# Top-k threshold with four counts and eight candidates, later far flag, alternating strips

**Trace summary.** One profiled execution on the slowest core, in us unless ns is written; L12 is line 12 of the kernel. 1 busy time (PEld: TensorE's weight loads), 2 busy tenths in 40 slices (PEclk: granted clock), 3 DMA queues, 4 the chain that ended last, 5 costly groups with the idle time before them and its releaser, 6 DMA issues. The chain is left out here.

```text
span 4147.8 us, 72696 instructions
## 1 busy us (share of the span) xinstructions
PE 3176.8 (77%) x23504; PEld 2501.4 (60%) x23504; DVE 3166.2 (76%) x8248; ACT 2606.4 (63%) x5852; POOL 1758.7 (42%) x4119
## 2 busy tenths in 40 slices
PE   2478887777767778887777888778876688877787
PEld 1356666566656666665655666656664566666666
DVE  5677889996468888989347788899925878899961
ACT  0566678765466667777346677677735667776751
POOL 2654444432455444343245544443324544544320
PEclk8567778767777777777767787777876687887787
DMA  3000000000000000000000000000000000000000
GB/s 112 1 1 4 4 4 4 1 3 5 4 4 2 4 4 4 4 3 1 6 4 4 4 4 2 4 4 3 3 7 4 1 4 4 4 3 2 3 3 3
DMA packets 23933, 25.07 MB, mean 6 GB/s; under 512 B 6278, under 2 KB 22679, under 8 KB 23450
## 3 DMA queue, kind: packets, MB, share of 16 engines
q1 hardware_dynamic: 13198, 12.11, 1.0%
q10 hardware_dynamic: 10252, 7.39, 0.6%
HBM read 15.30 MB, written 4.19 MB: 5 GB/s over the span
## 5 line engine op out<-in xcount | busy, mean ns | idle before, releaser
L940 ACT ACTIVATE signs<-scores,limit 128x384 bf16<-128x384 f32 (+7 forms) x1024 | 792.2, 774 | 162.9 <-POOL limit L1088 83.6
L1087 POOL TENSOR_SCALAR limit<-sums,step_size,next_limit 128x1 f32<-128x1 f32 x512 | 200.9, 392 | 1476.9 <-ACT signs L940 1475.4
L1266 DVE MAX8 tops<-rest 128x8 f32<-128x384 f32 (+7 forms) x1024 | 779.6, 761 | 36.4 <-DVE rest L1259 1.2
L948 ACT ACTIVATE probs<-ring 128x512 f32<-128x512 f32 (+3 forms) x768 | 376.2, 490 | 383.5 <-PE ring L699 354.6
L698 PE MATMUL ring<-qT,kT 128*128 128x128 bf16 x2304 | 411.1, 256 | 148.0 <-ACT oT L897 88.9
L940 ACT ACTIVATE signs<-scores,first_limit 128x512 bf16<-128x512 f32 (+7 forms) x512 | 396.8, 775 | 107.1 <-ACT probs L948 95.8
L1259 DVE SCALAR_TENSOR_TENSOR rest<-scores,limit 128x512 f32<-128x512 f32 (+7 forms) x512 | 420.6, 822 | 12.8 <-DVE X L1350 2.0
L1221 DVE TENSOR_SCALAR_CACHE_REDUCE scores<-sring 128x512 f32<-128x512 f32 (+3 forms) x768 | 399.6, 543 | 36.1 <-PE sring L672 35.3
L699 PE MATMUL ring<-identb,drop 128*128 128x128 bf16 x2304 | 411.0, 256 | 0.0
L698 PEld LDWEIGHTS ring<-qT,kT 128*128 128x128 bf16 x2304 | 272.4, 119 | 213.7 <-issue 146.2
L819 PE MATMUL ring<-xgT,w 128*128 128x128 f32 x2048 | 383.6, 312 | 2.8 <-ACT unsentT L897 2.6
(11 more groups left out here) (194 smaller groups left out, 7407.5 us busy)
## 6 DMA issues: line engine op xcount, KB each, us to landing
w<-in_W ACTq DMA_DIRECT2D x2, 2048.0 KB, 11.2
X<-in_x SPq DMA_DIRECT2D x32, 128.0 KB, 2.1
out<-X SPq DMA_DIRECT2D x32, 128.0 KB, 1.7
down_rows<-in_W_con ACTq DMA_DIRECT2D x1, 1024.0 KB, 6.1
up_rows<-in_W_expT SPq DMA_DIRECT2D x1, 1024.0 KB, 11.5
w_qkv<-in_WqkvT SPq DMA_DIRECT2D x1, 768.0 KB
down_tree<-in_down_tree ACTq DMA_DIRECT2D x1, 512.0 KB
up_tree<-in_up_tree SPq DMA_DIRECT2D x1, 512.0 KB
```

The lines of the kernel that those rows point to most:

```text
L940: nc.scalar.activation(signs[:, 0:width], scores[:, n % NS, 0:width], ACT.Sign, bias=at, scale=-1.0, accum_out=sums[:, n % NR, j:j + 1]).t ...
L948: nc.scalar.activation(probs[:, ex[0] % NP, 0:cw], ps[:, 0:cw], ACT.Exp, scale=1.0 / SCALE)\
L1266: nc.vector.max(tops[:, i:i + 8], left).then_inc(s["dve_step"], 1)
```

**Starting point.**

| what | value |
|---|---|
| median of 3 runs | 4144.58 us (4139.34 to 4145.34) |
| the profiled execution, its own time | 4149.56 us |
| its span | 4147.8 us |
| TensorE matmul busy | 3176.8 us (77%) |
| VectorE busy | 3166.2 us (76%) |
| ScalarE busy | 2606.4 us (63%) |
| GpSimd busy | 1758.7 us (42%) |
| mean granted TensorE clock | 0.755 |

**Reference program.**

```python
scores = jnp.where(tril, scores * jnp.exp(log_decay), -jnp.inf)
attn = jax.nn.softmax(scores, axis=-1)
kk = max(1, math.ceil(0.0487 * N))          # 50 of 1024
vals, _ = jax.lax.top_k(attn, kk)
attn = attn * (attn >= vals[..., -1:])
attn = attn / jnp.maximum(attn.sum(-1, keepdims=True), 1e-09)
out = jnp.einsum('bhij,bjhd->bihd', attn, v)
...
# layer 1: causal linear attention
kv_cumsum = jnp.cumsum(jnp.einsum('blhe,blhf->blhef', k, v), axis=1)
num = jnp.einsum('blhe,blhef->blhf', q, kv_cumsum)
den = jnp.einsum('blhe,blhe->blh', q, jnp.cumsum(k, axis=1))[..., None] + FEAT_EPS
```

**Modification.** Four counts in place of three: a fourth step, a fourth set of limits (`correct` keeps three bases and advances them), and a window of 8 in place of 16, so `select` has one MAX8 and no MATCH_REPLACE8; a row is far at more than 3.75 ranks off, before 7.75. ScalarE makes four counts in a slot, of two heads. The far flag is summed and fetched after the stages of the slot unless these hold certain uses of the dring banks (`flag_first`). The eight products of stages 10 and 11 are issued in the order a, b, a, b of the two strips of 16 rows, each strip with its own bank; before, four of the one strip, then four of the other.

```diff
@@ constants @@
-COUNTS = 3
-STEPS = (1.0, 0.5)
-WINDOW = 16
+COUNTS = 4
+STEPS = (1.0, 0.5, 0.4)
+WINDOW = 8
 AIM = TOPK - 0.5 - WINDOW / 2
 REACH = WINDOW / 2 - 0.5
 FAR = (REACH + 0.25) ** 2
@@ counts_in @@
-            return [(head, j) for head, j in ((n + 3, half), (n + 2, 2) if half == 0 else (None, 2))
-                    if head is not None and 0 <= head < HEADS]
+            return [(head, j) for head, j in ((n + 3, half), (n + 2, 2 + half)) if 0 <= head < HEADS]
@@ part @@
+            def flag_first(n):
+
+                return any(r in (12, 23) for r, _ in stages_at(n, own, older)) or any(q == 1 for q, _ in qstages_at(n, own))
@@ TensorE, stages 10 and 11 @@
-                            for a in ((0, 1) if r == 10 else (2, 3)):
-                                ps = dbank()
-                                at = slice(a * PAD, a * PAD + DH)
-                                for g in range(NG):
+                            pair = (0, 1) if r == 10 else (2, 3)
+                            banks = [dbank() for a in pair]
+                            for g in range(NG):
+                                for a, ps in zip(pair, banks):
+                                    at = slice(a * PAD, a * PAD + DH)
                                     last = nc.tensor.matmul(ps[:, g * P:(g + 1) * P], kT1[at, g, :], qT1[at, g, :], start=True, stop=True)
-                                last.then_inc(s["dfilled"], 1)
+                                    if g == NG - 1:
+                                        last.then_inc(s["dfilled"], 1)
@@ TensorE, order of a slot @@
-                        if own and 0 <= n + 1 < HEADS:
+                        if own and 0 <= n + 1 < HEADS and flag_first(n):
                             count_far(n + 1)
...
+                        if own and 0 <= n + 1 < HEADS and not flag_first(n):
+                            count_far(n + 1)
@@ GpSimd, correct @@
                         if j == 0:
-                            nc.gpsimd.tensor_scalar(limit[:, r, 1:2], at, step, next_limit[:, t % 2, 1, h:h + 1], ALU.mult, ALU.add)
-                            nc.gpsimd.tensor_scalar(limit[:, r, 0:1], at, step, next_limit[:, t % 2, 0, h:h + 1], ALU.mult, ALU.add)\
+                            nexts = [next_limit[:, t % 2, i, h:h + 1] for i in range(3)]
+                            nc.gpsimd.tensor_scalar(limit[:, r, 0:1], at, step, nexts[0], ALU.mult, ALU.add).then_inc(s["limit_set"], 1)
+                            nc.gpsimd.tensor_scalar(limit[:, r, 3:4], at, step, nexts[1], ALU.mult, ALU.add)
+                            nc.gpsimd.tensor_scalar(limit[:, r, 4:5], at, step, nexts[2], ALU.mult, ALU.add).then_inc(s["pool_step"], 1)
+                        elif j == 1:
+                            nc.gpsimd.tensor_scalar(limit[:, r, 1:2], at, step, limit[:, r, 3:4], ALU.mult, ALU.add)\
                               .then_inc(s["limit_set"], 1)
-                        elif j == 1:
-                            nc.gpsimd.tensor_scalar(limit[:, r, 2:3], at, step, limit[:, r, 1:2], ALU.mult, ALU.add)\
+                            nc.gpsimd.tensor_scalar(limit[:, r, 5:6], at, step, limit[:, r, 4:5], ALU.mult, ALU.add)\
+                              .then_inc(s["pool_step"], 1)
+                        elif j == 2:
+                            nc.gpsimd.tensor_scalar(limit[:, r, 2:3], at, step, limit[:, r, 5:6], ALU.mult, ALU.add)\
                               .then_inc(s["limit_set"], 1)
@@ VectorE, order of a slot @@
-                        if own and 0 <= n < HEADS:
+                        if own and 0 <= n < HEADS and flag_first(n - 1):
                             fetch_far(n)
...
+                        if own and 0 <= n < HEADS and not flag_first(n - 1):
+                            fetch_far(n)
                         if own and 0 <= n < HEADS:
                             select(n)
```

More of the change, by code:

```diff
@@ L490, in batch_blocks @@
         first_limit = sb("first_limit", [P, 2, H])
-        next_limit = sb("next_limit", [P, 2, 2, H])
+        next_limit = sb("next_limit", [P, 2, COUNTS - 1, H])
         scores = sb("scores", [P, NS, N])
@@ L496, in batch_blocks @@
         sums = sb("sums", [P, NR, COUNTS])
-        limit = sb("limit", [P, NR, 3])
+        limit = sb("limit", [P, NR, 6])
         rank = sb("rank_at", [P, NR])
@@ L934, in count @@
                             act.wait_ge(s["limit_set"], counted_upto(n, j - 1))
-                            at = limit[:, n % NR, (None, 0, 2)[j]:][:, 0:1]
+                            at = limit[:, n % NR, j - 1:j]
                         if counts[0] >= 1:
@@ L1066, in qstage @@
                             last = first_limit[:, half, :]
-                            for i in range(2):
+                            for i in range(COUNTS - 1):
                                 link(nc.gpsimd.tensor_scalar(spread[:, :], step[:, i, :], -aim(t), 1.0, ALU.mult, ALU.mult))
@@ L1070, in qstage @@
                                 last = next_limit[:, half, i, :]
-                                if i == 0:
+                                if i < COUNTS - 2:
                                     link(ins)
@@ L1078, in aim @@
                         return (t + 1) * P - 2 * AIM
+                    bases = {}
                     def correct(n, j):
@@ L1084, in correct @@
                         at = sums[:, r, j:j + 1]
-                        step = step_size[:, t % 2, min(j, 1), h:h + 1]
+                        if j > 0 and j < COUNTS - 1:
+                            pool.wait_ge(s["pool_step"], bases[n, j - 1])
+                        if j < COUNTS - 1:
+                            step = step_size[:, t % 2, j, h:h + 1]
                         if j == 0:
-                            nc.gpsimd.tensor_scalar(limit[:, r, 1:2], at, step, next_limit[:, t % 2, 1, h:h + 1], ALU.mult, ALU.add)
-                            nc.gpsimd.tensor_scalar(limit[:, r, 0:1], at, step, next_limit[:, t % 2, 0, h:h + 1], ALU.mult, ALU.add)\
+                            nexts = [next_limit[:, t % 2, i, h:h + 1] for i in range(3)]
[4 more added lines that the diff above has]
+                            nc.gpsimd.tensor_scalar(limit[:, r, 1:2], at, step, limit[:, r, 3:4], ALU.mult, ALU.add)\
                               .then_inc(s["limit_set"], 1)
-                        elif j == 1:
-                            nc.gpsimd.tensor_scalar(limit[:, r, 2:3], at, step, limit[:, r, 1:2], ALU.mult, ALU.add)\
+                            nc.gpsimd.tensor_scalar(limit[:, r, 5:6], at, step, limit[:, r, 4:5], ALU.mult, ALU.add)\
+                              .then_inc(s["pool_step"], 1)
+                        elif j == 2:
+                            nc.gpsimd.tensor_scalar(limit[:, r, 2:3], at, step, limit[:, r, 5:6], ALU.mult, ALU.add)\
                               .then_inc(s["limit_set"], 1)
@@ L1096, in correct @@
                               .then_inc(s["limit_set"], 1)
+                        if j < 2:
+                            steps[0] += 1
+                            bases[n, j] = steps[0]
                     def negate(n):
```

**Estimate beforehand.** No engine fills the kernel; VectorE is fullest in wide stretches, waits between engines bound narrow ones. A 165 us gain gave 4145 - 165 = 3980 us, the strips' gain and bank delays about cancelling; range 3850 to 4115 us.

**After the run.** Change in run time: +12.2%.

The changed kernel takes 4652.6 us (median of 4 runs, 4644.92 to 4655.88) against 4144.96 us for the kernel before beside it. The ratio is 1.1223, 95% interval 1.1203 to 1.1243: 508 us slower. The prediction was 3980 us.

A forecast was written before the change was run, and what follows sets the result against it.

The forecast's parts named there:

- the fourth count: One more count per head on ScalarE, 492 us over 512 heads, raising ScalarE to about 3,100 us, level with TensorE.
- VectorE's relief: Selection on VectorE: one MAX8 and the MATCH_REPLACE8 dropped from 512 heads, 770 us less work, leaving about 2,400 us.
- the wide stretches: Stretches with wide score tiles, VectorE fullest at 114.99 of 125 us; fullest engine to have 108 us after.
- the 165 us of the prediction: Whole span: net gain of about 4%, from 6% where it is wide and 1 to 3% elsewhere.
- ScalarE's longer slots also hold up the banks that TensorE waits for: Banks between ScalarE and TensorE: a loss of about as much as the 10 to 20 us gained by alternated products.
- the strips: Linear attention's 1024 alternated products, 206.4 us, may overlap between two strips of rows; gain of 10 to 20 us.
- the middle stretch: Mid-batch 125 us stretch: fullest engine to have about 105 us, ScalarE and TensorE level, in place of VectorE's 111.89 us.
- far from full: GpSimd, which takes the extra corrections; the forecast gave them no cost.
- the strongest way to the other side: Repeated selections on VectorE, about 10 us per tile; 22 of 512 would cost 220 us, giving about 4200 us.
- the chance of 0.13: Whole kernel: chance given to a slower result, against 0.83 for faster and 0.04 for within 0.2%.

**Why the prediction was wrong.**

The prediction was 3980 us; the changed kernel took 4652.6 us. The main cause is the fourth count with what it brings, 438 us: 245 us for its time on ScalarE alone, and 193 us for the later place of the last count and GpSimd's further corrections. The second cause is the repeated selections, 256 us. VectorE's relief gives back 180 us. From the runs, in the order in which the change can be built up:

| step | us | what it adds |
|---|---|---|
| kernel before | 4150 | |
| window of 8, nothing flagged | 3970.5 | -180 |
| and an idle fourth count on ScalarE | 4215.7 | +245 |
| and four real counts: last limit and flag two counts later, GpSimd's corrections (and the alternated strips) | 4408.6 | +193 |
| and the flag late | 4396.7 | -12 |
| and 34 repeated tiles (the change) | 4652.6 | +256 |

**VectorE's relief.** The prediction said that VectorE bounds the wide stretches, so that 770 us less work on it shortens them. With the window of 8 alone, and no tile repeated, the kernel took 3970.5 us, 180 us less than before (ratio 0.9562), and 14 wide heads of the second batch took 110.2 us instead of 119.7 us, from the masking pass of the first to that of the head behind the last. The direction was right. That the 165 us of the prediction lie so near 180 us is luck: they were what should be left after the fourth count. The prediction's rule, the busy time of the fullest engine, gives more for the relief by itself: in the wide stretch TensorE would be the fullest with 98.41 us in place of VectorE's 114.99 us, 14% less, and those heads took 8% less.

**The fourth count: the step that failed.** The prediction let ScalarE's added 492 us count only where they made ScalarE the fullest engine ("the fullest engine then has about 105 us"). It did name the mechanism, "ScalarE's longer slots also hold up the banks that TensorE waits for", but put only 10 to 20 us on it, as much as the strips were to bring. The runs showed 245 us for the count on ScalarE alone, against a gain of 165 us that was to be left after it. Counts in a slot stand on ScalarE between the exponentials and the copies that empty the ring banks TensorE waits for. An idle fourth count, read by nobody, took the kernel from 3970.5 to 4215.7 us, 245 us for 431 us of busy time, with ScalarE 65% busy before it. All of TensorE's waits for ScalarE together went from 548.7 to 787.7 us. Busy shares hid this: in the middle stretch the changed kernel's fullest engine has 104.79 us of busy time, as reckoned, in a stretch of 144 us. The Trainium skill, page "Perfetto Trace Analysis", section "Identifying the Most-Contended Engine", says to take the engine with the highest occupancy and improve it first. The case agrees: relieving VectorE, the fullest engine of the wide stretches, gained 180 us. What the case does not bear out is the reverse, on which the prediction's sum rested: that work given to an engine that is not the fullest costs next to nothing.

**The place of the last count: left out of the prediction.** The last count of a head moved from second to last in the slot, by about two counts. Its rank makes the flag, and TensorE multiplies the flag in the next slot, in its fixed order, ahead of the stages where the flag is early. With the idle count in the kernel and this order alone changed, and the same work on every engine, the time went from 4215.7 to 4390.8 us, and TensorE's wait in front of the flag's product from 151.1 to 364.3 us. That the 175 us pass through this wait is not shown: with four real counts and no repeats, summing the flag after the stages cut the wait from 372.6 to 205.2 us and the time only from 4408.6 to 4396.7 us. The order also holds GpSimd longer, and with it the parts that VectorE waits for (77.0 to 127.3 us). GpSimd's three further operations and its wait for the fourth count, added to the idle count without the later place, cost 74 us (4290.1 us); the prediction had called GpSimd "far from full" and given them nothing. The two costs, 175 and 74 us, overlap, since four real counts stand only 193 us above the idle one.

**The repeats: named as the strongest way to the other side.** The prediction said that a tile with a row outside the smaller window repeats its selection on VectorE, at 10 us for each, and that 22 such tiles would bring the kernel to 4200 us. The trace has 34 tiles. Without the repeats, and otherwise the changed kernel, the time was 4396.7 us, so they cost 256 us or 7.5 us for each, for 12.2 us of VectorE's busy time each (2740.0 against 2325.8 us). The price was near; the chance of 0.13 for a slower kernel was small for it. Nor do they explain the whole: even with none of them the change is 6% slower than the kernel before (ratio 1.0597), so 4200 us fell short by 450 us.

**The late flag.** It looked guilty in the trace: VectorE waits 593.8 us for it after and 125.3 us before. With the flag early again the kernel took 4636.8 us and that wait was 678.5 us. With the window of 8 alone, where nothing is late, it was 510.5 us in a kernel faster than before: VectorE had less work and waited longer at the next point where the program's order holds it. The wait is a result, not the cause of the loss. The late flag saves 12 us without the repeats and costs 16 us with them.

**The strips.** The prediction counted 10 to 20 us of gain for the alternated products. With the old order of the products the kernel took 4646.3 us against 4652.6 us, ratios 1.1195 and 1.1223 with intervals that overlap: no difference, though TensorE's busy time in them fell from 151.1 to 99.3 us. The Trainium skill, page "TensorEngine Tiling (Array Packing)", section "Tiling Modes", says that different tiles of the array can load weights and multiply in parallel. The trace agrees as far as it goes: the busy time fell to two thirds while one product took about as long (354 and 347 ns). In the old order they overlapped too, as 1024 times 354 ns is 362 us, more than the 151.1 us of busy time.

**What stays open.** That the idle fourth count costs its 245 us through the ring banks was read from TensorE's waits and the order of the program; no run took the three ring banks away as a limit. How the 193 us of the real counts divide between the later flag, the longer hold of GpSimd and its further operations is not separated. Other correction steps (`STEPS`), which might leave fewer tiles to repeat, were not tried.

**What to carry to other kernels.**

In a kernel whose engines step through slots in fixed order, work moved to an engine that is 65% busy need not be free: here 57% of it (245 of 431 us) went into the time. A run with the work idle, its result unread, tells the price by itself. Ask also where in the slot the result of the last dependent operation now falls and who waits for it; moving it by two operations cost 175 us here, about what the whole relief of the other engine gave. A rare slow path has to be counted in tiles times a price near its full length, 7.5 us of 12.2 us here, as TensorE and ScalarE stood for 8.44 and 6.36 us behind one of them. And a larger wait at such a point of the order is no evidence until its undoing has been timed: 167 us less of one wait brought 12 us.

**What the runs showed of the hardware.**

TensorE's products of 16 rows from two strips overlapped when issued alternately: 1024 of them had 99.3 us of busy time at 347 ns each, against 151.1 us at 354 ns in strip order with all else the same. Products overlapped in strip order too, since 1024 times 354 ns is 362 us; the alternation made them overlap more. The mean granted clock was by and large lower in the slower kernels: 0.773 at a span of 3970.5 us, 0.755 at 4147.8 us, 0.758 at 4209.8 us, 0.753 at 4296.1 us, 0.745 at 4390.7 us (0.734 at 4390.9 us in another kernel) and 0.717 at 4654.1 us, and TensorE's busy time for the same number of products rose from 3069.7 us in the first to 3203.1 us in the last. Which of the two drives the other no run separated.
